# Unread TensorE products in a twelve-stage kernel: new counts and new places, and six score products made twice

**Profiler page.** How to read it: one execution, slowest core, us unless ns; L and a number is a source line. 1 busy time by engine, 2 the same in 40 slices (tenths; PEclk the granted TensorE clock), 3 DMA queues, 4 the chain that set the end, 5 groups by cost and what they waited for, 6 DMA issues and landing times. The chain is left out here.

```text
span 653.6 us, 12306 instructions
## 1 busy us (share of the span) xinstructions
PE 559.4 (86%) x4966; PEld 339.5 (52%) x4967; DVE 436.9 (67%) x851; ACT 300.1 (46%) x369; POOL 133.0 (20%) x199
## 2 busy tenths in 40 slices
PE   8989998988889999887996394598888778999986
PEld 4745664676345566443442154294456324555645
DVE  6764326755867865654899999936646793786144
ACT  2868881324647677110665560030212253767711
POOL 3211001000000000204778999500100000000000
PEclk9999998997799999897998588699979987999999
DMA  8544490663200000001013035034300240000000
GB/s 215 140 134 130 115 365 4 188 169 88 88 2 2 2 2 2 3 0 52 1 72 124 2 147 115 15 80 94 128 2 1 81 209 0 3 2 2 3 0 4
DMA packets 17259, 45.48 MB, mean 70 GB/s; under 512 B 4153, under 2 KB 13226, under 8 KB 16362
## 3 DMA queue, kind: packets, MB, share of 16 engines
q1 hardware_dynamic: 17076, 44.47, 22.5%
q0 software_dynamic: 128, 0.23, 0.1%
HBM read 34.28 MB, written 8.29 MB: 65 GB/s over the span
## 5 line engine op out<-in xcount | busy, mean ns | idle before, releaser
L251 POOL TENSOR_TENSOR rstd<-rstd,minus_half 64x1 f32<-64x1 f32 x20 | 11.8, 588 | 417.6 <-DVE rstd L259 417.6
L300 PE MATMUL psum<-ones 128*128 128x512 f32 (+3 forms) x148 | 64.9, 564 | 6.8 <-PEq L3047 1.5
L1546 ACT ACTIVATE ring<-psum,l3x_gain_columns 128x1024 f32<-128x1024 f32 x49 | 54.3, 1113 | 28.9 <-PE psum L1437 28.9
L1546 ACT ACTIVATE ring<-psum,l1x_gain_columns 128x1024 f32<-128x1024 f32 x49 | 54.3, 1113 | 22.8 <-PE psum L1437 22.7
L1451 PE MATMUL psum<-ring,values 128*32 128x128 f32 x1568 | 64.0, 283 | 0.4 <-ACT ring L1546 0.4
L954 ACT ACTIVATE ring<-psum,l0x_key_scale 128x1024 f32<-128x1024 f32 x49 | 52.3, 1113 | 9.9 <-PE psum L841 9.4
L1451 PEld LDWEIGHTS psum<-ring,values 128*32 128x32 f32 x1568 | 37.6, 111 | 29.0 <-issue 25.7
L1651 DVE TENSOR_REDUCE l3x_tops<-psum 128x1 f32<-128x448 f32 x64 | 36.7, 619 | 13.2 <-PE psum L1426 13.1
L1651 DVE TENSOR_REDUCE l1x_tops<-psum 128x1 f32<-128x448 f32 x64 | 36.7, 620 | 10.2 <-PE psum L1426 10.1
L300 PEld LDWEIGHTS psum<-ones 128*128 128x128 f32 x148 | 25.9, 194 | 31.9 <-issue 30.6
L3261 DVE MAX8 l2x_best<-values 128x8 f32<-128x6272 f32 x6 | 40.1, 6691 | 0.1
(11 more groups left out here) (784 smaller groups left out, 1095.2 us busy)
## 6 DMA issues: line engine op xcount, KB each, us to landing
wide<-keys_aside SPq DMA_DIRECT2D x54, 224.0 KB, 3.8
experts<-in_experts SPq DMA_DIRECT2D x1, 4608.0 KB, 13.7
experts<-in_experts SPq DMA_DIRECT2D x1, 4096.0 KB, 14.9
keys_aside<-ring SPq DMA_DIRECT2D x7, 448.0 KB, 2.4
keys_aside<-experts SPq DMA_DIRECT2D x6, 448.0 KB, 2.6
ring<-in_ctx_tiles SPq DMA_DIRECT2D x1, 2352.0 KB, 8.5
experts<-in_experts SPq DMA_DIRECT2D x1, 2048.0 KB, 7.6
ctx_t<-in_ctx_t SPq DMA_DIRECT2D x3, 672.0 KB, 7.5
```

The costliest lines, as they stand in the source:

```text
L300: mem.nc.tensor.matmul(mem.psum[:, bank, 0:n * 128], mem.ones[:, :], spread(mem.ones[:, :], 1, [128, n, 128]), start=True, stop=True)
L1546: nc.scalar.activation(probs[:, t % PROBS, :].rearrange("p (b n) -> p b n", b=2), ps[:, pair:pair + 2, :], ACT.Exp, scale=exp_gain[:, :]). ...
```

**Old kernel.**

- median of three runs: 650.33 us
- the profiled execution: 655.37 us, span 653.6 us
- mean granted TensorE clock in it: 0.923
- TensorE busy: 559.4 us (86%), 4966 matmul records
- VectorE busy: 436.9 us (67%)
- ScalarE busy: 300.1 us (46%)
- GpSimd busy: 133.0 us (20%)
- DMA: 45.48 MB, mean 70 GB/s
- `fill` (L300): 148 records, 64.9 us busy

**Task.**

```python
x = x + L0_xattn(layernorm(x), ctx, ctx)      # 16 heads of 8, 6272 keys
x = x + L0_attn(layernorm(x))                 # RWKV time and channel mixing
x = x + L0_ffn(layernorm(x))                  # 8 experts, hidden 512, top 2, gelu
x = x + L1_xattn(layernorm(x), ctx)           # 16 heads of 8
x = x + L1_attn(layernorm(x))                 # rotary, grouped heads, causal
x = x + L1_ffn(layernorm(x))                  # fake-quantised gated FFN, 352
x = x + L2_xattn(layernorm(x), ctx, masks)    # 4 heads, best 32 keys, film, state kernel
x = x + L2_attn(layernorm(x))                 # local attention
x = x + L2_ffn(layernorm(x))                  # self attention, then 4x2 experts, hidden 256
x = x + L3_xattn(layernorm(x), ctx)           # 16 heads of 8
x = x + L3_attn(layernorm(x))                 # strictly causal attention, tanh
x = x + L3_ffn(layernorm(x))                  # shared expert and 8 experts, top 2
```

**Patch.** Unread products are added, shortened and lengthened, and three edits are of another kind:

- In the long attention, the wait for `low_ready` now stands ahead of the unread products before the queries' stack. Level 3 keeps 1024 columns there; level 1 gets 640, where it had none. Behind `turn_top(0)` come 512 columns (both levels).
- In the first scores, products with s = 1, g = 0 or 2 and n = 3, 4 or 5 are made twice into the same place: six more products for each of the two levels.
- `pe_out` takes a spare bank: 512 columns ahead of its first wait, 128 behind the second products. Behind the whole, `stage_topk_experts` adds 128.
- RWKV: 256 columns ahead of `a`, 256 ahead of `mixed`.
- Level-1 small heads: 1024 to 768 at the start, 256 new ahead of the wait for the copied weights, 384 to 512 behind it, and 2304 to 2048 behind the scores.
- Experts of levels 0 and 3: 896 to 768 at the start. Quantised FFN: twice 128 at the end. Level-2 experts' stage: 1024 to 768 at the start, 128 behind `zT`, 256 behind `qkv`.

```diff
@@ stage_long_attention
+    TWICE_FROM = 3
...
-                if level == 3:
-                    fill(mem, pe, 1024, 1)
+                if late_keys:
+                    pe.wait_ge(low_ready, len(late_keys))
+                fill(mem, pe, 1024 if level == 3 else 640, 1)
                 pe.wait_ge(*act_done.at("Q_stack"))
                 pe.wait_ge(*dve_done.at("Q_stack"))
-                if late_keys:
-                    pe.wait_ge(low_ready, len(late_keys))
...
-                        last = nc.tensor.matmul(ps[:, s * G + g, 0:HALF], Q_stack[0:96, 0, g, 128 * s:128 * s + 128],
-                                                stack[0:96, u, g, half], start=True, stop=True)
+                        for _ in range(2 if s == 1 and g % 2 == 0 and n >= TWICE_FROM else 1):
+                            last = nc.tensor.matmul(ps[:, s * G + g, 0:HALF],
+                                                    Q_stack[0:96, 0, g, 128 * s:128 * s + 128],
+                                                    stack[0:96, u, g, half], start=True, stop=True)
...
                 turn_top(0)
+                fill(mem, pe, 512, 0)
                 scores(0)
@@ stage_rwkv
                 early.pe(pe, 3)
+                fill(mem, pe, 256, 2)
                 pe.wait_ge(*dve_done.at("a"))
...
                 pe.wait_ge(mem.loaded["l0a"], 16)
+                fill(mem, pe, 256, 2)
                 pe.wait_ge(*dve_done.at("mixed"))
@@ Experts
-    def pe_out(self, pe):
+    def pe_out(self, pe, spare):
+
         mem, nc, w = self.mem, self.mem.nc, self.chunks
+        fill(mem, pe, 512, 7)
...
         last.then_inc(*mem.pe_done.mark("halves"))
+        fill(mem, pe, 128, spare)
         pe.wait_ge(*mem.dve_done.at("halves"))
@@ stage_topk_experts
-                fill(mem, pe, 896, 7)
+                fill(mem, pe, 768, 7)
...
-                experts.pe_out(pe)
+                experts.pe_out(pe, 5)
+                fill(mem, pe, 128, 1)
@@ stage_rope_attention
-                fill(mem, pe, 1024, 6)
+                fill(mem, pe, 768, 6)
...
                 mem.quantised.pe(pe, WEIGHT_BANKS)
+                fill(mem, pe, 256, 0)
                 pe.wait_ge(mem.quantised.copied, 4)
-                fill(mem, pe, 384, 6)
+                fill(mem, pe, 512, 6)
...
-                heads.pe(pe, "rotated", fillers=(2304, 640))
+                heads.pe(pe, "rotated", fillers=(2048, 640))
@@ stage_quantised_ffn
                 last.then_inc(*pe_done.mark("hT"))
+                fill(mem, pe, 128, 3)
...
                 last.then_inc(*pe_done.mark("out"))
+                fill(mem, pe, 128, 3)
@@ stage_transformer_experts
-                fill(mem, pe, 2 * 512, 7)
+                fill(mem, pe, 768, 7)
...
+                fill(mem, pe, 128, 7)
                 pe.wait_ge(mem.loaded["l2f"], 16)
...
+                fill(mem, pe, 256, 7)
                 pe.wait_ge(*dve_done.at("V"))
...
-                experts.pe_out(pe)
+                experts.pe_out(pe, 4)
```

**After the run.** The kernel now needs 1.4% less time.

The changed kernel took 641.58 us (median of four runs, 639.93 to 644.04), the kernel before on the same chip 651.58 (four runs, 650.32 to 655.16). The ratio is 0.9857 with a 95% interval of 0.9814 to 0.99: faster by 1.4%, 10.0 us. The forecast was 642.9 with a range of 636.5 to 650.4.

A forecast was written before the change was run, and what follows sets the result against it. Half clock where products stand on the chain was taken as the bound: clock terms sum to 14.8 us, 65% (9.6) plus 0.4 filler makes 10.0. Taken off profile or median, 645.4 or 640.3, middle 642.9 us; range 636.5 to 650.4.

The forecast's parts named there:

- RWKV: L1763 at full clock and a shorter wait before ScalarE's exponentials: 1.9 us together, bounds 0 and 2.4.
- level-1 projections: Key pairs and first value products from 147.38 us at full instead of half clock: 2.1 us.
- turned maxima, levels 1 and 3: TensorE turns VectorE's factor late behind unread products; at full clock they wait for VectorE: 1.4 and 2.7 us.
- first tiles of level 3: Start of level 3's tile loop at full clock, 98 matmul records against 62 in 6.83 us: 2.5 us.
- Fewer products: Level-1 small heads' filler cut from 2304 to 2048 columns gives 0.44 us; the cuts at stage starts taken as 0.
- Added products at no cost: Unread products fit their gaps at full clock, cost 0; upper end 2.9 us if the smaller ones all overran wholly.
- Doubled scores at no cost: Six more score products per long attention lie in TensorE's waits for VectorE: 0, upper end 1.3 us per level.
- How much of it stays: Some falls to half clock remain or newly appear, so 65% of 14.8, 9.6, plus 0.4: 10.0 us.
- The 5.04 us between profile and median: Profiled run above the median: profiling costs it (640.3), or timed runs had fewer half-clock stretches (645.4); middle 642.9.
- Rivals 2: Added products don't keep the clock, every half-clock stretch stays, only 0.4 remains: 649.9 us; chance 0.10.
- Rival 3: First scores of both levels stay at half clock, so added work costs 3.1 x 2 = 6.2 us: 656.1; chance 0.07.
- Rival 1: Half-clock falls move rather than go; 3.3 us saved with the filler's 0.4, 647 us; chance 0.17.

The follow-up runs named there:

- cuts: The kernel before with only the four shortened unread products, nothing added: 649.62 us, ratio 0.9969 against the kernel before.
- twice_all: The changed kernel with all 48 first scores made twice at each of the two levels: 647.71 us, ratio 0.9932 against the kernel before.
- after2: The changed kernel again, unaltered, in the second group of runs: 640.59 us, ratio 0.9836 against the kernel before.
- long: The kernel before with only the long attention's edits (640, moved wait, 512 behind the maxima, doubled scores): 650.15 us, ratio 0.9947.
- no_rwkv: The changed kernel without RWKV's two 256-column products: 645.21 us, ratio 0.987 against the kernel before.
- no_640_512: The changed kernel without the 640 columns ahead of the level-1 scores and the 512 behind the turned maxima; doubled scores stay: 644.4 us, ratio 0.9857.
- rest: The changed kernel with the long attentions as before (no 640, no doubled scores, no 512 behind the maxima): 644.27 us, ratio 0.9874.
- no_out: The changed kernel without the 512 columns ahead of the experts' second products and the 128 behind them: 641.52 us, ratio 0.9822.

**Why the prediction was right, step by step.**

The direction, the mechanism and most places held, and the time came out at 641.6 for 642.9. Below, "measured" is the gain of a piece of the chain between the two profiled executions, from the starts of the same instructions before and after.

| term | forecast at full clock | measured |
|---|---|---|
| RWKV | 1.9 | 2.3 |
| level-1 projections | 2.1 | 2.9 |
| level-1 scores | 2.2 | 2.5 (17.28 to 14.78) |
| turned maxima, levels 1 and 3 | 1.4 + 2.7 | 0.8 + 2.3 |
| first tiles of level 3 | 2.5 | 3.0 |
| level-2 small heads | 2.0 | 2.2 |
| shortened filler, level 1 | 0.4 | 0.6 |
| other pieces | 0 | 0.3 - 0.5 |
| sum | 15.2 | 16.4 |

The span fell by 15.5, since the changed kernel lost 0.95 us ahead of RWKV, where the change has nothing: the first six records of unread products took 5.30 us against 4.29, and the trace's first record of a full grant stands at 6.0 us against 4.0.

- **Fewer products.** Right. VectorE finishes the probabilities at 270.75 + 0.69 = 271.44 and the transposes start at 271.49. In cuts the level-1 heads take 0.6 us less than before, which bounds it.
- **Added products at no cost.** Right to 0.12 us. L1973 follows its 512 columns directly. The closing 128 columns hold back the next stage by 0.12 us each at the two places where they end behind the stage's last product; I had bounded that and taken 0.
- **Doubled scores at no cost.** Right: level 3 takes 523.16 - 508.06 = 15.10 us for the first scores, 15.11 before. twice_all bounds it from the other side.
- **Turned maxima.** The mechanism was right, the size 1.0 too large over both levels. The last group of `keep_on` still ends last: the factor is done at 177.34 + 0.20 = 177.54 and L1409 starts at 177.94, 0.4 later, and the same at level 3. I had said within 0.1.
- **How much of it stays.** The factor of 65% isn't borne out as it was reasoned. I took it because falls would remain and new ones come. In the profiled pair all seven places are at full clock: 655.37 - 15.2 = 640.2 is the forecast without the factor, 639.93 was measured, and the grant came out at 0.962, over the 0.94 to 0.95 that I named. They are at full clock in after2 as well, and in every kernel that keeps the added products of the place. New falls do come, but in the sparse attention: it costs 1.8 us more in after2 than in the first profile. Most of what the median lacks of the 15.4 us between these two executions lies in the kernel before. Its 46 runs beside the experiments reached from 646.66 to 657.22 us (median 651.8) with grants of 0.921 to 0.947 (median 0.933), and the changed kernel's ten from 639.93 to 644.04 (median 640.6) with grants of 0.957 to 0.965. So 15.4 is 3.6 by which the profile of before stands over its median, 0.7 by which that of after stands under its own, and 11.2 between the medians. Some of the seven stretches aren't in every execution of before (cuts and long lack two) and can't be gained in every one.
- **The 5.04 us between profile and median.** Of my two readings the second was true: profiling shows no cost (the changed kernel's profiled execution is the fastest of its ten), and the profile of before was a slow draw (9 of the 46 runs took as long or longer). A straight line through the 46 runs gives 0.31 us of time for each us at half clock (correlation 0.87). At the median grants half clock went from 13.4% of the span (87 us) to 7.6% (49), and 38 us at 0.31 are 12 us, near the 10.0 to 11.2 measured. The line itself, made of runs of the kernel before alone and carried on to 48.5 us, gives 640.2 for the changed kernel, whose median is 640.6: the fall in time is the fall in half clock. By my second reading I would have said 645.4. That the middle with 640.3 came within 1.3 us is luck in part: too small a factor and half of a wrong reading made up for each other.

**The rivals.** Rivals 2 (nothing held) and 3 (added work at half clock) fell with the windows at 1.00. Rival 3's price had the late 640 at both levels, though level 1 alone gets them, so it was 0.65 too high; and "all 14.8 from 650.33" in the chances is 635.5, the 635.1 there takes 15.2. Rival 1 (falls move) has a true part, the sparse attention: it takes as long in the first profile as before (0.1 us apart), and 1.8 us longer in after2. The ten executions' grants, all above the highest of the 46 before, show that most falls went. The Trainium skill, TensorE: Matmul & The Clock Gate, Part 1: The HAM clock gate, says that one and the same kernel has a differing number of slow products at its start from run to run, and that for modelling this first ramp is under 1% of a typical kernel's span. The traces agree with both: the first full grant stands at 4.0 us in the profile of before and at 6.0 in that of after, and half of the longer time, 3.0 us, is all that the ramp can have cost there, 0.5% of 638.1. The falls later in the kernel are another matter: they were worth 10.0 of 651.58 us in the medians, 1.5%, and 2.4% between the two profiles.

**Which parts do it.** That half clock is what was gained is shown; how it divides among the edits is not. Taken out one by one, against the changed kernel and each by the kernel before of its group: RWKV's products cost 2.5 to 3.5 us of the median (1.5 at their place in the profile), the 640 and 512 together 1.7 to 2.7 (0.7 at their place), the closing 128 columns of two stage types 2.5 to 3.4, the doubled scores 2.2 to 3.1 (less than 0.1 at their place), the 512 and 128 in `pe_out` nothing. Every one of these ratios has an interval that overlaps the changed kernel's. What carries more is the grant: 0.955 or 0.957 in eleven of the twelve runs of no_rwkv and no_640_512, 0.957 to 0.965 in the changed kernel's ten. The fall at RWKV comes back in no_rwkv and the one at the level-1 scores in both kernels without the 640 (no_640_512 and rest). The three kernels whose profile fell at 39 us are those whose first full grant stands at 4.8 to 5.3 us, while in the other eleven it stands earlier or later. The program is the same up to there, so the moment of the first grant seems to have a part in where falls come; three executions don't prove it. For this reason no_640_512 and rest differ from the changed kernel's profiles in that as well as in the edit. twice_all, with its first grant at 5.3, had the 640 and no fall at the level-1 scores, which speaks for the products.

I had taken the gap of 1.03 us that the 512 columns fill for what drops the clock at 147 us; with it open (no_out) the clock stays, and in cuts and long it stays without any of the additions there. What drops it there in some executions isn't settled.

**What to carry to other kernels.**

Price half clock by what stands on the chain behind it, here about 0.3 us for each us at half, and compare the grants of many executions before trusting one profile: that of before stood 3.6 us above its kernel's median and showed stretches that other executions don't have. Compare each kernel with the kernel before of the same group of runs, and look where in the profile a loss lies before it is put down to an edit: no_640_512's lost 5.0 us, 0.7 of it at the edit's place and 1.6 ahead of it. Filling the widest gap of the experts (1.03 us) was worth nothing. Where unread products lie between waits of another engine, work up to that engine's pace is free, and beyond it that work sets the pace (six doubled products 0 us; forty-eight, 10.1 us of work, cost 2.6).

**What the runs showed of the hardware that was not expected.**

- The same program gets another granted clock in another execution: the changed kernel's first profile has no half clock at 434 us, its second has 3.3 us of it, on unread products that then take 10.50 us instead of 8.80.
- Full clock is first granted at 4.0 us in one execution and at 6.0 in another, worth 0.95 us of span; over the fourteen traces it is 4.0 to 7.0 us.
- A closing product of 128 columns holds back the next stage by 0.12 us; the kernel without three of them has a median 3.4 us higher, with ratios whose intervals overlap.
